# Square roots of the combine weights: once per batch before the row writes, or once per loaded tile after them

### What is the reference?

```python
w = weights[conditions]
h = einsum('bct,bcd->bdt', x, w)                       # 4096 tokens x 256
scores = sigmoid(h @ gate_w.T)
# best 2 of 4 groups by (scores + bias), then best 8 experts in them -> topi
wsel = take_along_axis(scores, topi, axis=1)
wsel = wsel / wsel.sum(-1, keepdims=True) * 2.5
cw = zeros((T, 32)).at[arange(T)[:, None], topi].add(wsel)
x_lat = h @ fc1_w.T
e = square(relu(einsum('tl,eil->eti', x_lat, w1))) * cw.T[:, :, None]
routed = einsum('eti,eli->tl', e, w2) @ fc2_w.T
shared = square(relu(h @ up_w.T)) @ down_w.T
x + (shared + routed)
```

### Which lines change?

The rows now carry the combine weights themselves. When a tile's scales have been loaded, ScalarE computes a square root of them, and VectorE refines it in four small steps and writes it over the loaded scales; the transpose waits for that. The roots over whole batches (a first guess by integer arithmetic and three rounds of refinement) are gone. The seed and the roots of tiles 0 to 2 stand before the first expert unit, those of tile i + 3 in tile i. The Sqrt function is called once in the routing stage on a dummy, after the last scores. GpSimd's row writes are in bursts of two tiles (four writes); a burst waits until the one before the last has landed, where before there was one wait in the middle of each of the first two batches.

```diff
-                    if n == FIRST_TILE[k] + BT and k < 2:
-
-                        pool.wait_ge(rows_scattered, TOP_GROUPS * n * DMA)
+                    burst = n // BURST
+                    if n % BURST == 0 and burst >= 2:
+
+                        pool.wait_ge(rows_scattered[burst % 2], burst // 2 * BURST * TOP_GROUPS * DMA)
                     for which in range(TOP_GROUPS):
                         pool.indirect_dma_start(
                             rows_dram, bass.IndirectOffsetOnAxis(ap=slot_idx[:, which, n:n + 1], axis=0),
-                            payload[:, n, :], None).then_inc(rows_scattered, DMA)
+                            payload[:, n, :], None).then_inc(rows_scattered[burst % 2], DMA)
...
-                pe.wait_ge(sid_loaded[i % SID_RING], (i // SID_RING + 1) * DMA)
-
+                pe.wait_ge(roots_ready, i + 1)
...
+            def seed_root(i):
+                if i == 0:
+                    act.wait_ge(const_step, 5)
+                else:
+                    act.wait_ge(roots_ready, i)
+                act.wait_ge(sid_loaded[i % SID_RING], (i // SID_RING + 1) * DMA)
+                act.activation(root_seed[:, 0:ROWS_OF[i], :],
+                               sid_sb[:, i % SID_RING, 0:ROWS_OF[i], 0:GROUP_SIZE].bitcast(f32),
+                               ACT.Sqrt, bias=tiny[:, :]).then_inc(seed_ready, 1)
...
+            seed_root(0)
+            seed_root(1)
             copy_s(0)
             store_s(0)
             round_x(0)
+            seed_root(2)
...
+                if i + 3 < X_TILES:
+                    seed_root(i + 3)
                 square(i, 1)
...
-                dve.scalar_tensor_tensor(cw[:, 0:NT[k], :], work[:, 0:NT[k], :], ROUTED_SCALE,
-                                         total[:, 0:NT[k]].unsqueeze(2).to_broadcast([P, NT[k], EXPERTS]),
-                                         ALU.mult, ALU.mult).then_inc(cw_ready, 1)
-
-            def roots(k):
-
-                dve.wait_ge(cw_ready, k + 1)
-                step(dve.tensor_scalar(clamped[:, 0:NT[k], :], cw[:, 0:NT[k], :], TINY, None, ALU.max))
-                steps_done()
-                step(dve.tensor_scalar(root[:, 0:NT[k], :].bitcast(i32), clamped[:, 0:NT[k], :].bitcast(i32), -0.5, INVERSE_ROOT,
-                                       ALU.mult, ALU.add))
-                steps_done()
-                for _ in range(ROOT_STEPS):
-                    step(dve.tensor_tensor(squared[:, 0:NT[k], :], root[:, 0:NT[k], :], root[:, 0:NT[k], :], ALU.mult))
-                    steps_done()
-                    step(dve.scalar_tensor_tensor(squared[:, 0:NT[k], :], squared[:, 0:NT[k], :], -0.5, clamped[:, 0:NT[k], :],
-                                                  ALU.mult, ALU.mult))
-                    steps_done()
-                    step(dve.scalar_tensor_tensor(root[:, 0:NT[k], :], squared[:, 0:NT[k], :], 1.5, root[:, 0:NT[k], :],
-                                                  ALU.add, ALU.mult))
-                    steps_done()
+                step(dve.tensor_scalar(total[:, 0:NT[k]], total[:, 0:NT[k]], ROUTED_SCALE, None, ALU.mult))
+                steps_done()
                 dst = payload[:, tiles_of(k), LAT:ROW].rearrange("q n (g c) -> q n g c", c=PER_GROUP)
-
-                def by_group(t):
-                    return t[:, 0:NT[k], :].rearrange("q n (g c) -> q n g c", c=GROUP_SIZE)
-
-                dve.tensor_tensor(dst[:, :, :, 0:GROUP_SIZE], by_group(cw), by_group(root), ALU.mult)\
-                    .then_inc(s_ready, 1)
+                dve.tensor_tensor(dst[:, :, :, 0:GROUP_SIZE],
+                                  work[:, 0:NT[k], :].rearrange("q n (g c) -> q n g c", c=GROUP_SIZE),
+                                  total[:, 0:NT[k]].unsqueeze(2).unsqueeze(3).to_broadcast([P, NT[k], GROUPS, GROUP_SIZE]),
+                                  ALU.mult).then_inc(s_ready, 1)
+
+            def root_of_scales(i):
+                scales = sid_sb[:, i % SID_RING, 0:ROWS_OF[i], 0:GROUP_SIZE].bitcast(f32)
+                seed, inverse, guess = (t[:, 0:ROWS_OF[i], :] for t in (root_seed, seed_inverse, root_first))
+                dve.wait_ge(seed_ready, i + 1)
+                dve.wait_ge(sid_loaded[i % SID_RING], (i // SID_RING + 1) * DMA)
+                if i > 0:
+                    dve.wait_ge(roots_ready, i)
+                dve.reciprocal(inverse, seed).then_inc(root_step, 1)
+                dve.wait_ge(root_step, 3 * i + 1)
+                dve.tensor_tensor(guess, scales, inverse, ALU.mult).then_inc(root_step, 1)
+                dve.wait_ge(root_step, 3 * i + 2)
+                dve.scalar_tensor_tensor(inverse, guess, -0.5, inverse, ALU.mult, ALU.mult).then_inc(root_step, 1)
+                dve.wait_ge(root_step, 3 * i + 3)
+                dve.scalar_tensor_tensor(scales, inverse, 1.5, guess, ALU.add, ALU.mult).then_inc(roots_ready, 1)
...
             rest(15)
+            root_of_scales(0)
+            root_of_scales(1)
             rest_of_x(0)
+            root_of_scales(2)
             add_shared(7)
...
                 if i + 1 < X_TILES:
                     rest_of_x(i + 1)
+                if i + 3 < X_TILES:
+                    root_of_scales(i + 3)
                 rest(unit_of(i, 2))
```

More of the change, by code:

```diff
@@ L39 @@
 SCORES_RING = 4
+BURST = 2
 SLOTS = TOKENS * TOP_GROUPS
@@ L65 @@
 TINY = 1e-30
-INVERSE_ROOT = float(0x5f3759df)
-ROOT_STEPS = 3
 WARM_UP = 80
@@ L149, in adaln_ffn @@
         zero = sb("zero", [P, 1])
+        tiny = sb("tiny", [P, 1])
+        root_seed, seed_inverse, root_first = (
+            sb(n, [P, BT, GROUP_SIZE]) for n in ("root_seed", "seed_inverse", "root_first"))
         table_load = sb("table_load", [P, 1])
@@ L166, in adaln_ffn @@
             .rearrange("q (n e) -> q n e", e=EXPERTS) for n in range(4))
-        cw, clamped, root, squared = (s_t[:, n // 2, (n % 2) * NB * EXPERTS:(n % 2 + 1) * NB * EXPERTS]
-                                      .rearrange("q (n e) -> q n e", e=EXPERTS) for n in range(4))
         top8 = sb("top8", [P, NB, 8])
@@ L226, in adaln_ffn @@
         pads_stored = sem("pads_stored")
-        rows_scattered = sem("rows_scattered")
+        rows_scattered = sems("rows_scattered", 2)
         rows_loaded = sems("rows_loaded", 2)
@@ L262, in adaln_ffn @@
         s_t_copied = sem("s_t_copied")
+        seed_ready = sem("seed_ready")
         y_hi_ready = sem("y_hi_ready")
@@ L272, in adaln_ffn @@
         so_far_ready = sem("so_far_ready")
-        cw_ready = sem("cw_ready")
+        root_step = sem("root_step")
+        roots_ready = sem("roots_ready")
         s_ready = sem("s_ready")
@@ L304, in tiles_of @@
             return slice(FIRST_TILE[k], FIRST_TILE[k + 1])
-        def scatters(k):
-            return FIRST_TILE[k + 1] * TOP_GROUPS * DMA
         @block.sync
@@ L463, in _ @@
             sp.wait_ge(dummy_stored, DMA)
-            sp.wait_ge(rows_scattered, scatters(BATCHES - 1))
+            for parity in range(2):
+                sp.wait_ge(rows_scattered[parity], TILES // 2 * TOP_GROUPS * DMA)
             load_sid(0)
@@ L510, in _ @@
             pool.memset(tri[:, :], 0.0).then_inc(const_step, 1)
-            pool.wait_ge(const_step, 4)
+            pool.memset(tiny[:, :], TINY).then_inc(const_step, 1)
+            pool.wait_ge(const_step, 5)
             pool.affine_select(out=ident[:, :], in_=ident[:, :], compare_op=ALU.not_equal, fill=1.0, base=0,
@@ L875, in latent_and_scores @@
                 if b >= SCORES_RING:
-                    act.wait_ge(cw_ready, BATCH_OF[b - SCORES_RING] + 1)
+                    act.wait_ge(s_ready, BATCH_OF[b - SCORES_RING] + 1)
                 act.activation(scores[:, b % SCORES_RING, :, :].rearrange("q (a m) c -> q a m c", m=2),
@@ L987, in _ @@
             latent_and_scores(7)
+            act.wait_ge(table_loaded, 1)
+            act.activation(table_load[:, :], zero[:, :], ACT.Sqrt).then_inc(table_loaded, 1)
             round_weights(2)
@@ L1350, in _ @@
             rest_of_weights(0)
-            roots(0)
             rest(2)
@@ L1363, in _ @@
             add_shared(1)
-            roots(1)
             rest_of_weights(1)
@@ L1375, in _ @@
             combine_weights(2)
-            roots(2)
             rest_of_projection(7)
@@ L1390, in _ @@
             combine_weights(3)
-            roots(3)
             rest(9)
@@ L1402, in _ @@
             combine_weights(4)
-            roots(4)
             add_shared(5)
```

### What does the profiler show before the change?

One profiled execution on the slowest core, in us unless ns is written; L12 is line 12 of the kernel. 1 busy time (PEld: TensorE's weight loads), 2 busy tenths in 40 slices (PEclk: granted clock), 3 DMA queues, 4 the chain that ended last, 5 costly groups with the idle time before them and its releaser, 6 DMA issues. The chain is left out here.

```text
span 436.7 us, 7018 instructions
## 1 busy us (share of the span) xinstructions
PE 389.1 (89%) x2261; PEld 339.1 (78%) x2261; DVE 307.2 (70%) x581; ACT 253.4 (58%) x330; POOL 195.9 (45%) x153
## 2 busy tenths in 40 slices
PE   8797989999989929799999999999999999999620
PEld 8787989999979829488888888888888888898610
DVE  0247997999898832687887877877878878777300
ACT  1364352734655521777787777787777877876410
POOL 5000066757776700005455665453534456336562
PEclk9999998999999977999999999999999999999955
DMA  6992382662663678779999998999999989997432
GB/s 173 245 288 78 110 321 95 221 205 84 226 231 102 201 253 267 229 240 233 290 306 270 278 277 217 236 212 317 332 357 265 196 221 304 347 273 127 61 39 34
DMA packets 66825, 95.65 MB, mean 219 GB/s; under 512 B 19359, under 2 KB 48150, under 8 KB 66198
## 3 DMA queue, kind: packets, MB, share of 16 engines
q1 hardware_dynamic: 52786, 79.81, 56.6%
q0 software_dynamic: 13296, 15.08, 20.0%
q10 hardware_dynamic: 708, 0.32, 0.3%
HBM read 94.48 MB, written 30.18 MB: 285 GB/s over the span
## 5 line engine op out<-in xcount | busy, mean ns | idle before, releaser
L565 POOL DMA_INDIRECT out_x<-res,sid_sb x70 | 120.1, 1715 | 158.6 <-DMA out_x<-res,sid_sb 71.6
L1052 DVE TENSOR_TENSOR act_lo<-act_full,act_hi 128x1024 fp32r<-128x1024 f32 (+3 forms) x92 | 105.8, 1150 | 22.8 <-ACT act_full L915 17.7
L1320 DVE SCALAR_TENSOR_TENSOR scaled<-h_banks,cond_bd 128x1024 f32<-128x1024 f32 (+3 forms) x76 | 86.5, 1138 | 37.8 <-PE h_banks L735 37.7
L544 POOL DMA_INDIRECT rows_dram<-payload,slot_idx x64 | 68.9, 1077 | 53.9 <-DVE payload L1193 30.4
L735 PE MATMUL h_banks<-xc_hi,w_ring 128*128 128x512 f32 (+1 forms) x272 | 86.6, 400 | 2.0 <-issue 0.6
L756 PE MATMUL y_banks<-act_hi,w_ring 128*128 128x512 f32 (+1 forms) x272 | 71.8, 386 | 4.5 <-ACT act_hi L913 4.5
L913 ACT ACTIVATE act_hi<-scaled 128x1024 fp32r<-128x1024 f32 (+3 forms) x76 | 75.0, 986 | 1.4 <-ACT s_t L928 0.7
L915 ACT ACTIVATE act_full<-scaled 128x1024 f32<-128x1024 f32 (+3 forms) x76 | 74.7, 983 | 0.0
L756 PEld LDWEIGHTS y_banks<-act_hi,w_ring 128*128 128x128 f32 x272 | 50.5, 190 | 15.3 <-ACT act_hi L913 4.0
L735 PEld LDWEIGHTS h_banks<-xc_hi,w_ring 128*128 128x128 f32 x272 | 45.9, 189 | 12.8 <-issue 4.9
L735 PE MATMUL h_banks<-xc_lo,w_ring 128*128 128x512 f32 (+1 forms) x136 | 52.4, 385 | 0.0
(11 more groups left out here) (180 smaller groups left out, 672.2 us busy)
## 6 DMA issues: line engine op xcount, KB each, us to landing
w_ring<-w_dram SPq DMA_DIRECT2D x68, 512.0 KB
cond_bd<-s_dram SPq DMA_DIRECT2D x64, 512.0 KB, 5.7
w_dram<-w_ring SPq DMA_DIRECT2D x8, 1024.0 KB, 7.4
x_in<-in_x SPq DMA_DIRECT2D x8, 512.0 KB, 7.0
res<-in_experts_raw SPq DMA_DIRECT2D x4, 1024.0 KB, 10.1
out_x<-x_in SPq DMA_DIRECT2D x8, 512.0 KB, 3.6
rows_sb<-rows_dram SPq DMA_DIRECT2D x16, 256.0 KB, 5.0
rows_dram<-in_pad_rows SPq DMA_DIRECT2D x5, 328.0 KB, 4.7
```

What stands on the lines that cost most here:

```text
L544: pool.indirect_dma_start(rows_dram, bass.IndirectOffsetOnAxis(ap=slot_idx[:, which, n:n + 1], axis=0), payload[:, n, :], None).then_inc(r ...
L565: pool.indirect_dma_start(out, bass.IndirectOffsetOnAxis(ap=sid_sb[:, i % SID_RING, j, GROUP_SIZE:PER_GROUP], axis=0), res[:, i % 2, j * H ...
L1052: dve.tensor_tensor(lo, full, hi.bitcast(f32), ALU.subtract).then_inc(act_lo_ready, 1)
L1320: dve.scalar_tensor_tensor(pair(scaled, i, u), h, 0.0, scale, ALU.max, ALU.mult).then_inc(scaled_ready, 1)
```

### How fast was the old version?

| what | value |
|---|---|
| measured time, median of 3 runs | 440.31 us |
| profiled execution: time / span | 438.56 us / 436.7 us |
| granted TensorE clock, mean | 0.958 |
| TensorE busy (matmuls) | 389.1 us, 89% |
| VectorE busy | 307.2 us, 70% |
| ScalarE busy | 253.4 us, 58% |
| GpSimd busy | 195.9 us, 45% |
| TensorE / VectorE busy in 50 to 150 us | 95.9 / 89.9 us of 100 |
| TensorE / VectorE busy in 150 to 170 us | 12.1 / 5.6 us of 20, clock 0.74 |
| TensorE / VectorE busy in 200 to 400 us | 198.3 / 159.1 us of 200 |

### Faster or slower?

The edit cost 0.75% of the run time.

The changed kernel takes 443.34 us (median of 37 runs, 439.73 to 448.11) against 439.9 us for the kernel before (37 runs beside them, 436.7 to 444.43). The ratio is 1.0075, 95% interval 1.0051 to 1.0098: some 3.3 us slower. Ratios and intervals here leave out the executions that took over 1.5% more than the fastest of their kernel (their slow state), while the medians hold all of them. The profiled execution took 445.35 us (span 443.5), 6.8 us more than the one before (438.56); part of that difference is the draw of the two traces, as both lie away from their medians, on opposite sides.

A forecast was written before the change was run, and what follows sets the result against it. TensorE, nearly full, was taken to bound the routing stage, with SyncE's transfer queue also setting the boundary. Terms -3.6 + 6.5 + 1 + 2 gave about +5 to +6 us: 445.5 us, range 438 to 452.

The forecast's parts named there:

- the delay at the first square: Second tile's first square, at the boundary between routing and expert stages: 5 to 8 us later, less the 3.6 us gained.
- The likeliest class: Whole kernel: slower by over 1%, chance 0.50, against 0.33 within 1% and 0.17 faster by over 1%.
- The gain in the routing stage: Routing stage: removing the batch roots gives back TensorE's waits for VectorE, 3.6 us, and not much more.
- earlier row writes: Routing stage: writes start earlier and lose long waits, but SyncE's queue up to the first scale load hides that.
- The first roots: Boundary: a ScalarE root and four VectorE steps between first scale load and first transpose add 1.4 us.
- The slip of the copy: Boundary: first scale copy slips 3 to 4 us behind the second seed, by load landing times of 4 to 6 us.
- What held the first scaling: Boundary: third root, 1.4 us, then shared addition and first scaling, 2.5 us, before the first expert unit.
- The lower clock: After the boundary: TensorE's longer idle time may cost 1 us more at a lowered clock.
- The expert stage: Each tile adds 1.0 us to VectorE and 0.25 us to ScalarE, mostly absorbed: 0.1 us a tile, 2 us.

The follow-up runs named there:

- the boundary edit: Changed kernel with VectorE's root steps of the third tile put behind the shared addition and first two scalings: ratio 1.0120 to the kernel before.

### Why was the prediction nearly right, and where its terms were off?

The prediction was 445.5 us, +1.2%, with a range of 438 to 452; measured were 443.34 us, +0.75%. The direction holds and so does the frame: a small gain in the routing stage, a larger loss between the stages, a small loss per tile. That the total is so near is luck in part: the gain was put 2.3 us too high, and the delay at the first square, 6.5 us, some 3 to 4 us too high, so the two errors largely offset each other. The likeliest class was taken to be a loss above 1%; the measured loss is below it, its interval included. Term by term:

**The main cause of the loss.** Root work that VectorE had done beside a full TensorE was moved behind the scale loads, where TensorE waits for it. Between the last shared relu and the first square of the second tile the kernel now takes 37.2 us instead of 32.7, and with the roots taken out entirely 33.3. In the expert stage one ScalarE operation per tile, the first estimate of the root, adds 0.21 us to 13.33 us, for 14 tiles 2.8 us; in one trace each, with the estimate removed from the stage and the four VectorE steps kept the period is 13.33, with the steps removed and the estimate kept 13.53. Moved to a place where ScalarE was waiting anyway, the estimate costs nothing of the period.

**The gain in the routing stage, forecast at 3.6 us.** The step was: of some 20 us of VectorE work removed only what TensorE waits for VectorE comes back. Its bound was right: TensorE's waits for VectorE fell from 3.6 to 1.7 us, and VectorE's busy time from 50 to 150 us from 89.9 to 70.1 us, with the stage ending 0.2 us earlier in the trace. Taking the whole wait as gain was too much: 1.7 us of it remained, and a new pause of 0.8 us came ahead of another product of the shared layer. Between traces of full granted clock the stage is 1.3 to 1.4 us shorter, and with all roots removed the kernel is 1.1 us faster than before by the middle value (interval: 2.9 us faster to 0.7 us slower). That earlier row writes would give nothing was right: with the new waits between bursts of row writes as the only change the ratio was 1.0015 (0.9976 to 1.0054). And a part may have been given back in clock: in six of eight traces with the lighter stage the granted clock from 70 to 80 us was 0.66 to 0.69, where the two traces with the batch roots had 0.83 and 1.00, and the work in question took 27.2 us instead of 24.0. Whether the lighter stage brings that lower clock about, or ten traces only look that way, is open.

**The first roots, forecast at 1.4 us each with a copy 3 to 4 us late.** The latency was right (seed at 163.07, last step over at 164.45, the first transpose 1.2 us late). The slip of the copy was wrong: the second load landed 2.6 us after it was issued, not 4 to 6, so the first scale copy was 1.2 us late, and the third load was issued at 173.11 us, no later than before (173.17). The forecast of 5 to 8 us at the first square was therefore too large: it came 2.5 us later. Counted from the last shared relu it is 2.7 us, and 3.8 in a second trace of the same kernel.

**What held the first scaling.** The prediction had the order right (third root, shared addition, scaling) and put 1.4 + 2.5 us on it. That held: from the third seed to the first square it took 3.7 us against these 3.9. The trace has the third seed at 175.70, the addition at 177.00 and the scaling at 178.13, against 171.97 and 173.36 before. With the third root put behind the first two scalings, 1.6 us of the 4.5 came back in the trace. The remaining 2.9 us all lie ahead of the first square. What the prediction did not see is that ScalarE puts this square behind the copy of the third tile's scales, so that the third root holds it along a second way, through the third transpose. How the 2.9 us divide between the roots ahead of the first and of the third transpose was not measured.

**The lower clock, forecast at 1 us.** It was at most 1.8 us: the delay grew from 2.5 us at the first square to 4.3 at the fifth, in a stretch with a granted clock of 0.69 against 1.00. TensorE ran at 1.2 GHz in part of it, after waits of 1.5 and 2.1 us close together. In the second trace of the kernel the delay grew by 0.6 us only (clock 0.83), and with the third root behind the scalings not at all (clock 0.83 too). So the wait for the scaling may have a share in the 1.8 us; the two were not separated.

**The expert stage, forecast at 2 us, measured at 2.8.** The size was nearly right and the reason was not. The forecast named 1.0 us of VectorE and 0.25 us of ScalarE work in a tile, looked at VectorE's waits alone, took most of both for absorbed and put 0.1 us a tile on the rest. VectorE had slack at the place where the steps stand (its waits for TensorE fell from 34.9 to 23.7 us), while ScalarE's estimate stood ahead of a square in the one chain of the tile without any: result copy, square, VectorE's rest and scaling, TensorE's next product. An operation's length said nothing; the idle time ahead of its successors did.

**What does not add up.** The two losses read from the traces sum to 7.3 us, and the kernel is 3.3 us slower. The routing stage would have to give 4 us; it gives 1.3 to 1.4 at full clock, and the version without roots 1.1, at most 2.9. Nor did the shorter boundary, or the moved estimate alone, show in their times (ratios 1.0120 and 1.0109, six runs each); only both together did (1.0023), against the version with the boundary edit alone. Single executions of the changed kernel lie between 439.7 and 448.1 us, and two things that traces of the same kernel differ in, 3 us ahead of the fourth projection and 3 us between the fifth and the seventh, make up a good part of that. The losses by place are shown in traces; how they sum in the median is not.

On the function table: the call of Sqrt on a dummy in the routing stage loads a table in 1.28 us (ScalarE, 109.48 us), and it is the only load besides that at the start, so the later squares, relus and copies do not reload one. The Trainium skill, page "ScalarE: Activation LUTs", section "What ACT_TABLE_LOAD costs", gives about 1283 ns for such a load, and the trace agrees; its section "Table sets: the hidden batching unit" says that cheap functions such as relu and copy are in every set, and the trace agrees.

Whether that load is free is open; the trace speaks against it. ScalarE's rounding of a group of expert weights stands behind it, VectorE then waits 1.97 us for the rounding, and the next weights are fetched into the same buffer only after that. Their rounding starts late, and so do the relu and the squares behind it and the product that takes them:

```profile
109.48 1.28 ACT L999 ACT_TABLE_LOAD   x1
...
112.03 2.39 DVE L1080 TENSOR_TENSOR w_ring<-res,w_ring 128x1024 fp32r<-128x1024 f32 x2 [1.97 <-ACT w_ring L903]
...
115.13 1.39 SPq L321 DMA_DIRECT2D res<-in_experts_raw  x1
...
125.09 2.01 ACT L903 ACTIVATE w_ring<-res 128x1024 fp32r<-128x1024 f32 x2 [3.77 <-DMA res<-in_experts_raw]
...
131.48 0.35 PE L684 MATMUL y_banks<-small_hi,act_hi 128*128 128x256 f32 x1 [0.78 <-issue]
```

In the kernel before the fetch is issued at 113.81 and the rounding starts at 123.84. All eight traces with the call have the pause of TensorE at the end of these lines, 0.7 to 0.9 us, and the two without have none there. It is the new pause of 0.8 us named above. The batch roots differ as well between these kernels, and no run leaves out the call alone.

### What carries over to other kernels?

Before moving work from a busy engine in one stage to an idle one in the next, ask what each operation stands in front of, not how long it is or how busy its engine is: here 0.95 us on VectorE was free and a 0.3 us operation on ScalarE, which moves the next by 0.21 us, cost 0.2 us in each tile. An engine works in order, so a step that waits for a load also holds back what is queued behind it and needs no load (here a scaling that had started 4.8 us earlier in the kernel before). And relieving an engine in a stage that another one bounds gives at most that one's waits for it: read them first.

### What did the runs show of the hardware?

One and the same kernel had two ways through the same 24 to 27 us of routing work, with granted clocks of 0.68 and 1.00 from 70 to 80 us, and a difference of 3.2 us in the time. This was seen in two traces of it. TensorE's two pauses in that work were alike: 0.92 and 0.44 us (at 63.80 and 69.28 us) in the execution whose clock fell, 0.91 and 0.44 us (at 66.88 and 72.36 us) in the other. So these pauses alone do not say which way it goes.

Reciprocal on VectorE took 0.19, 0.24, 0.29 and 0.35 us on 128x8, 128x16, 128x24 and 128x32 elements, where the multiplications on the same tiles took 0.17 to 0.19 us.
